# A one-core attention, state-space and expert kernel: its last stages reordered, with eight raw weight buffers and the gate computed on rows before their norm

### What does this kernel compute?

```python
x = x + attention(layernorm(x), ctx)        # one head, 8192 keys, several linear maps
def ssm(x):                                 # on layernorm(x)
    xn = layernorm(x) * ln_g + ln_b
    u, z = split(xn @ in_w.T + in_b)
    y = irfft(rfft(u, 2*L) * rfft(kernel, 2*L))[:L]   # long convolution over the rows
    y = (y * silu(z)) @ out_w.T + out_b
    return clip(y + layernorm(x), -10, 10)
x = x + ssm(x)
def ffn(x):                                 # on layernorm(x)
    sel = argmax(softmax(x @ gate_w + gate_b))        # one of 8 experts per row
    return x @ expert_w[sel] + expert_b[sel]
x = x + ffn(layernorm(x))
```

### Which lines change?

- The split weights that are ready before mixing are four instead of two, and raw weights go through eight buffers instead of four: four buffers of earlier stages are added. SP's order of loads and stores changes with them, and normed rows are stored in halves of a batch.
- The gate's logits are computed from transposed rows that are not normed yet, in plain float32 without splitting; mean and scale are applied to the logits afterwards, with column sums of the gate from a small product.
- ScalarE applies the norm to the rows (scale and shift computed by VectorE) and forms the scaled residual; GpSimd only adds the output bias to it.
- Of the first batch's four inverse-transform tiles two move behind the second batch's spectra; the second batch's inverse transform and the first batch's output product are interleaved. ScalarE rounds the second batch's input only when all four tiles have their bias.

```diff
-EARLY = 2
-RAW = (0, 1, 0, 1, 2, 3, 0, 1, 2, 3, 0, 1, 2, 3, 0)
+EARLY = 4
+RAW = (0, 4, 5, 0, 1, 0, 2, 3, 6, 7, 1, 0, 2, 3, 6)
...
-TAIL_JOBS = (tiles_at(1, "inT0", "pooledT", "inT1") + [f"GT.{n}" for n in range(4)] + tiles_at(1, "x_attn")
-             + tiles("outT") + tiles_at(0, "yT") + tiles_at(1, "normT", "u") + ["z.0@1"] + spectrum_jobs(1) + tiles_at(1, "z")[1:]
-             + tiles_at(0, "x_ssm") + tiles_at(1, "yT", "x_ssm") + tiles_at(0, "ffnT") + tiles_at(1, "ffnT")
-             + ["logits@0", "logits@1", "logit_columns", "ranks", "slots"] + MIX_JOBS)
+TAIL_JOBS = (tiles_at(1, "inT0", "pooledT", "inT1") + [f"GT.{n}" for n in range(4)] + ["gate_sums"] + tiles_at(1, "x_attn")
+             + tiles("outT") + tiles_at(0, "yT")[:2] + tiles_at(1, "normT", "u") + ["z.0@1"] + spectrum_jobs(1)
+             + tiles_at(0, "yT")[2:] + tiles_at(1, "z")[1:] + tiles_at(0, "x_ssm")[:2] + tiles_at(1, "yT")
+             + tiles_at(0, "x_ssm")[2:] + tiles_at(1, "x_ssm") + tiles_at(0, "ffnT") + tiles_at(1, "ffnT")[:2]
+             + ["logits@0"] + tiles_at(1, "ffnT")[2:] + ["logits@1", "logit_columns", "ranks", "slots"] + MIX_JOBS)
...
-        u_hl = [hlA, hlD]
+        u_hl = [hlA, hlB]
         y_hl = [[hlF, hlD], [hlB, hlD]]
         gated_hl = [hlF, hlA]
-        ffn_hl = [hlF, hlB]
-        weights_hl = [hlC, hlD, hlE, hlA, hlF, hlB]
+        weights_hl = [hlC, hlB, hlD, hlF, hlE, hlA]
...
-        raw = [stage[0], stage[1], zT, rows]
+        raw = [stage[0], stage[1], zT, rows, qc1, resid0, xb[:, 0], xb[:, 1]]
...
                     elif n == 1:
                         sp.wait_ge(gated_lo_done[1], T)
+                    elif n in (4, 5):
+                        sp.wait_ge(product_step, PRODUCTS * (TRIPS + 2))
                     else:
-                        sp.wait_ge(filled, JOB["ffnT.3@1"] + 1)
-                        sp.wait_ge(norm_stored, 32)
+                        sp.wait_ge(norm_stored, 16 * B * 2)
+                        sp.wait_ge(x_stored, 16 * B)
...
-            def store_rows(b):
-
-                sp.wait_ge(rows_ready, ROWS[f"ffn@{b}"] + 1)
-                sp.dma_start(mixed_tiles[b][:, :, 0:D], resid[b][:]).then_inc(norm_stored, 16)
+            def store_x(b):
+                evacuated_by(sp, f"x_ssm.3@{b}")
+                sp.dma_start(mixed_tiles[b][:, :, D:2 * D], xb[:, b]).then_inc(x_stored, 16)
+
+            def store_rows(b, half):
+
+                two = slice(2 * half, 2 * half + 2)
+                sp.wait_ge(ffn_rows, T * b + 2 * half + 2)
+                sp.dma_start(mixed_tiles[b][:, two, 0:D], resid[b][:, two]).then_inc(norm_stored, 16)
...
             fixed_load(1)
             fixed_load(2)
+            fixed_load(4)
+            store_x(0)
+            fixed_load(3)
+            store_x(1)
             for b in range(B):
-                evacuated_by(sp, f"x_ssm.3@{b}")
-                sp.dma_start(mixed_tiles[b][:, :, D:2 * D], xb[:, b]).then_inc(x_stored, 16)
-            fixed_load(3)
-            for b in range(B):
-                store_rows(b)
-            fixed_load(4)
-            for g in (5, 6, 7):
-                fixed_load(g)
+                for half in range(2):
+                    store_rows(b, half)
+            fixed_load(5)
+            sp.wait_ge(gathered[2], 16)
+            fixed_load(6)
+            fixed_load(7)
             sp.wait_ge(experts_chosen, 1)
...
+            def sum_gate():
+
+                dst = open_bank("gate_sums")
+                pe.wait_ge(one_ready, 1)
+                pe.wait_ge(in_small, 16 * 3)
+                for t in range(T):
+                    last = nc.tensor.matmul(dst[:, 0:E], one[:].to_broadcast([P, P]), gate_raw[:, t, :],
+                                            start=(t == 0), stop=(t == T - 1))
+                last.then_inc(filled, 1)
...
-                outputs_in_time(0)
+                outputs_in_time(0, range(2))
                 row_transposes("normT.#@1", rows, ROWS["norm@1"])
                 for k in range(T):
                     evacuated_from(f"normT.{k}@1")
                     product(open_bank(f"u.{k}@1")[:], hlA, k, hlB).then_inc(filled, 1)
                 z_tiles(range(1))
                 input_spectra(1)
+                outputs_in_time(0, range(2, T))
                 z_tiles(range(1, T))
+                outputs_by_frequency(1, 0)
                 evacuated_from("outT.3")
-                project_out(0)
-                outputs_by_frequency(1)
-                project_out(1)
-                for b in range(B):
-                    turn_ffn(b)
-                for b in range(B):
-                    gate_logits(b)
+                project_out(0, range(2))
+                outputs_by_frequency(1, 1)
+                project_out(0, range(2, T))
+                project_out(1, range(T))
+                for t in range(T):
+                    turn_ffn(0, t)
+                for t in range(2):
+                    turn_ffn(1, t)
+                gate_logits(0)
+                for t in range(2, T):
+                    turn_ffn(1, t)
+                gate_logits(1)
                 turn_logits()
...
+            def turn_ffn(b, t):
+                dst = open_bank(f"ffnT.{t}@{b}")
+                evacuated_from(f"x_ssm.{t}@{b}")
+                for k in range(T):
+                    last = nc.tensor.transpose(dst[:, k * P:(k + 1) * P], xb[:, b, t, k * P:(k + 1) * P], ident[:])
+                last.then_inc(filled, 1)
 
             def gate_logits(b):
-                pe.wait_ge(gate_ready, 1)
+                dst = open_bank(f"logits@{b}")
                 evacuated_from(f"ffnT.3@{b}")
-                dst = open_bank(f"logits@{b}")
-                for t in range(T):
-                    for a, c in PASSES:
-                        last = nc.tensor.matmul(dst[0:E, :], gate_hl[:, a, t, :], ffn_hl[b][:, c, t, :],
-                                                start=(t == 0 and (a, c) == PASSES[0]),
-                                                stop=(t == T - 1 and (a, c) == PASSES[-1]))
+                for k in range(T):
+                    last = nc.tensor.matmul(dst[0:E, :], gate_raw[:, k, :], spectra[:, T * b:T * b + T, k * P:(k + 1) * P],
+                                            start=(k == 0), stop=(k == T - 1))
                 last.then_inc(filled, 1)
 
...
             def round_inputs(b):
+                if b == 1:
+                    act.wait_ge(u_biased, T)
                 for k in range(T):
                     if b == 0:
                         act.wait_ge(evacuated, EVAC[f"u.{k}@0"])
-                    else:
-                        act.wait_ge(u_biased, k + 1)
...
+            def residual(b):
+
+                if b == 0:
+                    act.wait_ge(x_back[0], 16 * T)
+                    filled_by(act, "normT.3@1")
+                else:
+                    act.wait_ge(gated_lo_done[0], T)
+                for t in range(T):
+                    nc.scalar.activation(resid[b][:, t, :], xb[:, b, t, :], ACT.Identity, scale=rstds[1 + b][:, 0, t:t + 1],
+                                         bias=resid_shift[:, b, t:t + 1]).then_inc(resid_scaled, 1)
+
+            def turned_ffn(b, ts):
+                act.wait_ge(y_lo_done[1], 2 * T)
+                for t in ts:
+                    copy_out(f"ffnT.{t}@{b}", spectra[:, T * b + t, :])
+
+            def normalize_outputs(b):
+                act.wait_ge(ffn_scaled, 1)
+                scales = rstds[0].rearrange("p b t -> p (b t)")
+                for t in range(T):
+                    n = T * b + t
+                    nc.scalar.activation(resid[b][:, t, :], xb[:, b, t, :], ACT.Identity, scale=scales[:, n:n + 1],
+                                         bias=ffn_shift[:, n:n + 1]).then_inc(ffn_rows, 1)
...
-                    filled_by(act, ("z.3@1", "yT.3@1", "x_ssm.3@1", "x_ssm.3@1", "logits@0", "logits@1")[g])
+                    filled_by(act, ("z.3@1", "yT.3@1", "yT.3@1", "x_ssm.3@0", "x_ssm.3@1", "x_ssm.3@1")[g])
...
                 round_jobs("outT.#", outT)
                 round_rows("normT.#@1", hlA)
-                round_gated(0)
+                residual(0)
                 round_inputs(1)
                 gates(1, range(1))
                 copy_spectra(1)
+                round_outputs(0)
+                round_gated(0)
                 gates(1, range(1, T))
-                round_outputs(0)
                 weights(0)
                 round_outputs(1)
+                residual(1)
                 round_gated(1)
                 weights(1)
-                for b in range(B):
-                    round_rows(f"ffnT.#@{b}", ffn_hl[b])
-                for b in range(B):
-                    copy_logits(b)
                 weights(2)
+                turned_ffn(0, range(T))
+                turned_ffn(1, range(2))
                 weights(3)
+                copy_logits(0)
+                turned_ffn(1, range(2, T))
+                normalize_outputs(0)
```

(153 more changed lines are left out.)

1 line of the change is left out of this document (added).

### Where does the old version spend its time?

One profiled execution on the slowest core, in us unless ns is written; L12 is line 12 of the kernel. 1 busy time (PEld: TensorE's weight loads), 2 busy tenths in 40 slices (PEclk: granted clock), 3 DMA queues, 4 the chain that ended last, 5 costly groups with the idle time before them and its releaser, 6 DMA issues.

```text
span 1176.7 us, 16454 instructions
## 1 busy us (share of the span) xinstructions
PE 1105.8 (94%) x4945; PEld 893.7 (76%) x4945; DVE 861.4 (73%) x1787; ACT 513.6 (44%) x1091; POOL 545.1 (46%) x588
## 2 busy tenths in 40 slices
PE   7999999999999999999999999999999999865787
PEld 5787877788888888878878888888888798753554
DVE  7953697899888888865387777777776666995464
ACT  4221164565555555443554454444443523224331
POOL 4702254344444444312367657657656419622222
PEclk9999999999999999999999999999999999976879
DMA  8311578877676775423387668678676410055771
GB/s 281 106 48 36 88 193 203 201 198 190 188 201 180 188 194 163 127 81 72 78 208 203 183 174 218 177 189 204 177 176 185 133 37 1 2 208 207 268 263 36
DMA packets 202198, 184.36 MB, mean 157 GB/s; under 512 B 18160, under 2 KB 147216, under 8 KB 202146
## 3 DMA queue, kind: packets, MB, share of 16 engines
q1 hardware_dynamic: 180930, 141.26, 46.6%
q10 hardware_dynamic: 17856, 32.51, 7.9%
q0 software_dynamic: 3360, 9.97, 2.3%
HBM read 142.77 MB, written 42.73 MB: 158 GB/s over the span
## 4 chain that ended last, share of the span: by engine, by line
PE 73%; DVE 12%; DMA 6%; issue 4%; POOL 2%; ACT 2%; SPq 1%; POOLq 0%; ACTq 0%; DVEq 0%
PE bank L621 36%; PE bank L760 27%; PE bank L809 2%; DMA stage<-in_L_ffn_expert_w_dram 2%; PE bank L629 1%; PE bank L990 1%; DMA zT<-in_L_ffn_expert_w_dram 1%; PE bank L655 1%; PE bank L847 1%; DVE probs L364 1%; DMA resid<-p_rows 1%; DVE h L1420 1%; DMA spectra<-in_ctx_dram 1%; DVE bnst L1398 1%; DMA stage<-in_L_xattn_hW_dram 1%
## 5 line engine op out<-in xcount | busy, mean ns | idle before, releaser
L1135 ACT ACTIVATE probs<-bank,nbias 128x512 f32<-128x512 f32 x128 | 88.2, 689 | 242.8 <-DVE nbias L1546 242.7
L760 PE MATMUL bank<-hl_A,probsT 128*128 128x512 f32 x768 | 191.9, 399 | 2.2 <-issue 2.2
L760 PE MATMUL bank<-hl_F,probsT 128*128 128x512 f32 x768 | 190.4, 397 | 1.9 <-issue 1.6
L621 PE MATMUL bank<-hl_B,hl_D 128*128 128x512 f32 x768 | 185.0, 391 | 4.7 <-POOL hl_B L1934 4.0
L621 PE MATMUL bank<-hl_C,hl_D 128*128 128x512 f32 x768 | 185.3, 390 | 0.0
L1541 DVE TENSOR_REDUCE mx<-bank 128x1 f32<-128x512 f32 x128 | 87.8, 686 | 131.6 <-PE bank L621 131.5
L760 PEld LDWEIGHTS bank<-hl_A,probsT 128*128 128x128 f32 x768 | 145.3, 190 | 37.1 <-issue 2.6
L621 PEld LDWEIGHTS bank<-hl_B,hl_D 128*128 128x128 f32 x768 | 143.8, 188 | 37.7 <-issue 4.8
L760 PEld LDWEIGHTS bank<-hl_F,probsT 128*128 128x128 f32 x768 | 144.1, 188 | 36.6 <-issue 2.0
L621 PEld LDWEIGHTS bank<-hl_C,hl_D 128*128 128x128 f32 x768 | 144.2, 188 | 31.5
L1927 POOL TENSOR_TENSOR hl_F<-stage,hl_F 128x512 fp32r<-128x512 f32 x64 | 84.6, 1321 | 165.2 <-ACT hl_F L1102 165.1
(11 more groups left out here) (415 smaller groups left out, 1884.1 us busy)
## 6 DMA issues: line engine op xcount, KB each, us to landing
p_rows<-probs ACTq DMA_DIRECT2D x124, 256.0 KB, 3.1
stage<-in_ctx_dram SPq DMA_DIRECT2D x112, 256.0 KB, 3.1
spectra<-in_ctx_dram SPq DMA_DIRECT2D x64, 256.0 KB, 5.9
xb<-in_ctx_dram SPq DMA_DIRECT2D x64, 256.0 KB, 5.7
resid<-p_rows SPq DMA_DIRECT2D x248, 64.0 KB, 2.1
stage<-in_L_ffn_expert_w_dram SPq DMA_DIRECT2D x9, 1024.0 KB
h<-p_rows SPq DMA_DIRECT2D x124, 64.0 KB, 2.2
obB<-p_rows SPq DMA_DIRECT2D x124, 64.0 KB, 2.0
```

Of the source, the lines that this page charges most:

```text
L621: last = nc.tensor.matmul(dst, lhs[:, a, t, k * P:(k + 1) * P], rhs[:, c, t, :], start=(t == 0 and (a, c) == PASSES[0]), stop=(t == T - 1 ...
L760: last = nc.tensor.matmul(obank[u % 2][:], probsT[u % 2][:, a, j, :], nat[b][par][:, c, j, :], start=(j == 0 and (a, c) == PASSES[0]), sto ...
L1135: nc.scalar.activation(dst, src, ACT.Exp, bias=nbias[:, q:q + 1], scale=SCALE, accum_out=rsum[:, q:q + 1]).then_inc(probs_ready, 1)
```

### How fast was the old version?

| | before |
|---|---|
| median of 3 executions | 1177.58 us (1174.59 to 1179.32) |
| profiled execution, its own time | 1178.42 us |
| span of the profile | 1176.7 us |
| PE busy | 1105.8 us (94%) |
| DVE busy | 861.4 us (73%) |
| ACT busy | 513.6 us (44%) |
| POOL busy | 545.1 us (46%) |
| chain that ended last | PE 73%, DVE 12%, DMA 6% |

### What was expected?

The prediction took VectorE to set the pace up to the norm, TensorE then to starve before the gate, and the mixing to wait for weights. Gains of 4 + 8 + 22 = 34 us gave 1144 us, range 1134 to 1160.

### Did it help?

The kernel now needs 2.4% less time.

The changed kernel takes 1148.25 us (1147.02 to 1149.98), against 1177.19 us (1174.59 to 1179.32) for the kernel before: 28.9 us less, ratio 0.976 with a 95% interval of 0.9735 to 0.9784. The profiled executions span 1145.3 and 1176.7 us, 31.4 us apart.

The account below looks back on a forecast made before the run.

Parts of the forecast that it names:

- the sum of 34 us: Whole kernel: gains of 4 us for earlier spectra, 8 us for the gate and 22 us for the mixing.
- the mixing of the 15 expert groups: First transposes to last matmul: loads run ahead with eight buffers and four early weights, 88.8 to 66 us, gaining 22.
- the 34 us above the pace: Mixing before the change: 88.8 us against 55 us for fifteen groups at 3.6 us; most of the difference is waiting for weights.
- The 11 us allowed on top: Mixing: added to 55 us for gathers and scatters sharing the queues and slower first groups, giving 66 us.
- The gate ahead of the norm: Last statistics to gate's first step, 16.9 us: raw rows start early, norm leaves the path, about half remains; 8 us gained.
- The earlier spectra: Second batch's spectra pass two inverse-transform tiles, about 5.8 us of TensorE; later rounding and TensorE's order take some back; 4 us gained.
- The forecast way to lose: Loads stay bandwidth-bound, early weights queue behind stores: mixing stays 89 us, gate 10 us longer, 4 us lost, 1187 us; slower 0.04.

### Why was the prediction right, and which terms were off?

The prediction was 1144 us, range 1134 to 1160; 1148.25 us was measured. Its direction and the gain of each of its three parts came out, but one reason, that the norm leaves the path to the gate, did not hold, and the sum of 34 us was 5 us too high: 2.0 us in the mixing, 1.5 us in a stretch without a term, the rest in small amounts.

**The main cause: the mixing of the 15 expert groups, forecast -22 us, measured -20.0 us (88.8 to 68.8 us).** That loads would run ahead was right: from 1094.66 on no wait of ScalarE, which splits the weights, ends with a load any more. With four raw buffers and two weights split beforehand put back, the changed kernel's mixing took 91.6 us and the kernel 1168.6 us. But the reason given, eight buffers and four early weights together, was more than is needed: with four buffers in the late rotation and four early weights the mixing took 69.3 us, with two early weights and more buffers 71.8 us. Counted in the code, either one gives four groups between a buffer's release and its next use, where the kernel before had two, 7.6 us. A load of up to 8.9 us and the splitting behind it did not fit in two.

The 20 us are idle time of TensorE (11.6 us) and its clock (8.4 us less busy for the same 255 matmuls). The prediction had no term for the clock: it put most of the 34 us above the pace down to waiting for weights, but only 18.3 us of the 88.8 were idle, and the rest of the 34 us was slower work. Before, a group's twelve matmuls took 4.58 to 5.46 us behind four of the waits, 5.12 us in the first group and about 3.05 us otherwise. In the slow stretch that is left, right behind a wait, the granted clock was 0.54, close to the lower of its two levels, 1.2 GHz; in the 45.5 us behind it, without a gap, it was 1.00, which is 2.4 GHz. The Trainium skill, page "TensorE: Matmul & The Clock Gate", section "What's actually happening", has the throttled level as the default that activity releases; this trace agrees.

The term of the mixing that was mis-sized is the pace. The prediction took 3.6 us per group from the last four of the kernel before, whose last two have no following transposes; the steady pace is 3.82 us, fifteen of them 57.3 us instead of 55. The 11 us allowed on top, for shared queues and slow first groups, came out at 11.5. Of these, 7.6 us are one wait, for the seventh weight, and the slow group behind it. The weight's load is issued at 1074.99, since SP's program has it behind the third gather, and is 10.15 us long in the chain that ended last. It runs beside other gathers and the next loads, with 365 GB/s in all and the DMA engines at a share of 1.00; the gathers go through GpSimd's queue and the loads through SP's, so it is the rate that they share and not a queue. ScalarE waits 7.57 us for the load. TensorE then waits 5.21 us and runs the next group in 5.45 us. That group uses the third weight, which was split before the mixing: it waits because ScalarE's program copies the group's turned rows only behind the split of the seventh weight. No run issues this load earlier, runs it alone or moves that copy ahead, so what each would save is open.

The chain that ended last, and ScalarE's rows of the timeline, of the changed kernel:

```profile
1069.28 5.68 DMA spectra<-mixed,gather_rows
1074.99 10.15 DMA zT<-in_L_ffn_expert_w_dram
1088.69 5.45 PE bank L1019 x12
```

```profile
1085.15 2.19 ACT L1298 ACTIVATE hl_C<-zT 128x512 fp32r<-128x512 f32 x4 [7.57 <-DMA zT<-in_L_ffn_expert_w_dram]
1087.25 0.57 ACT L1304 ACTIVATE probsT<-bank 128x512 fp32r<-128x512 f32 x1
```

**The gate ahead of the norm, forecast -8 us, measured -7.6 us (16.9 to 9.3 us, from VectorE's last statistics to its first operation on the finished logits).** The forecast was that transposes and the first batch's logits run while VectorE still adds outputs, that the norm leaves the path, and that one batch's share of the chain remains. The early start is shown: with the transposes of the raw rows held until the scales were known, this stretch took 18.9 us and the kernel 1158.4 us. But the norm did not leave the path. The second batch's logits are done at 1050.91, and ScalarE copies them only at 1053.09, because its program applies the norm to the first batch's rows first, and that waits for the scale and shift from VectorE:

```profile
1047.32 3.59 PE L967 MATMUL bank<-spectra,gate_raw 128*8 128x512 f32 x8 [0.89 <-ACT spectra L1200]
...
1050.26 2.93 ACT L1287 ACTIVATE rows<-xb,ffn_shift,rstd 128x512 f32<-128x512 f32 x4 [3.08 <-DVE ffn_shift L1810]
1053.09 0.57 ACT L1204 ACTIVATE h<-bank 8x512 f32<-8x512 f32 x1
1053.71 0.59 PE L977 MATMUL bank<-ident,h 8*128 8x8 f32 x4 [2.46 <-ACT h L1204]
```

So the 9.3 us are the norm's chain, about 2 us of it two operations of VectorE that were held up (last section). Where these were not, with two weights split beforehand, the stretch took 7.0 us. That the forecast's size came out so closely is in part luck. It had no term for what follows. From the gate's first step to the first gathered rows it takes 16.8 instead of 15.3 us. Half a microsecond is the added operations (first step to one-hot table: 1.28 us before, 1.80 us after), 0.9 us is the ranking products between that table and its ranks (1.58 and 2.51 us); the granted clock over the stretch is 0.50, and was 0.59.

**The earlier spectra, forecast -4 us, measured -3.6 us, from the attention output to VectorE's last statistics.** The four tile rows that moved behind the spectra are 5.8 us of TensorE, and the forecast let the later rounding of the input and TensorE's order take 1.8 of them back. The spectra start 4.1 us sooner, counted from the attention output. What took the rest is another wait: TensorE stands 1.58 us for VectorE's remainders of the normed rows, which begin only at 961.04, behind VectorE's gating of the first two tiles. The later rounding cost nothing there, as the spectra's matmuls start at 975.70, where the matmuls ahead of them end (972.79 plus 2.88 us). From the start of the spectra on, VectorE's stretch to the last statistics grew by 0.5 us. With the two tiles put back ahead of the norm, 3.0 us were lost again; the other 0.6 us is not assigned.

The remaining -1.6 us of the profiled pair lie ahead of the attention output, which starts at 941.42 before and at 939.80 after. They are not shown to be the change's: in five more runs of the changed kernel, with edits that act only later, it starts at 942.95 to 945.14, so one run differs from another by more than that. Without the 1.6 us the stages give 29.8 us, near the 28.9 us of the medians. The forecast way to lose, an in-order load queue that holds early weights behind stores, did not show: the six weights loaded ahead of the gathers were all issued by 1056.91, 14 us before the first group.

### What carries over to other kernels?

When a ring of buffers feeds a pipeline, count the steps between the release of a buffer and the use of its next content, multiply by the steady pace, and compare with the load's time from issue to landing plus what must still be done to it. More buffers and an earlier release buy the same steps, so buy them where they are cheap, and expect little more once they suffice. And where the reduction of rows (a norm's mean and scale) can be applied behind a product, start the product on the raw rows; the gain was in starting early, not in doing less. Then look at what the engines' programs put ahead of the last copy: here it was the norm itself, which so stayed on the path.

### What did the runs show of the hardware?

Two integer operations of VectorE on 128 by 8 elements took 1.20 and 1.18 us in the changed kernel, while GpSimd split the fourth weight. Its timeline:

```profile
1043.23 4.95 POOL L1971 TENSOR_TENSOR hl_F<-stage,hl_F 128x512 fp32r<-128x512 f32 x4 [3.00 <-ACT hl_F L1298]
...
1045.57 0.20 DVE L1803 TENSOR_SCALAR var<-mv_out 128x8 f32<-128x8 f32 x1
1045.80 1.20 DVE L1804 TENSOR_SCALAR seed<-var 128x8 int32<-128x8 int32 x1
1047.03 1.18 DVE L1805 TENSOR_SCALAR rstd<-seed 128x8 int32<-128x8 int32 x1
1048.24 0.17 DVE L1807 TENSOR_TENSOR newton<-rstd 128x8 f32<-128x8 f32 x1
```

With only two weights split beforehand nothing runs on GpSimd there, and the same two lines take 0.17 us:

```profile
1049.66 0.17 DVE L1804 TENSOR_SCALAR seed<-var 128x8 int32<-128x8 int32 x1
1049.87 0.17 DVE L1805 TENSOR_SCALAR rstd<-seed 128x8 int32<-128x8 int32 x1
```

Four early weights are not what matters: with the gate's transposes held back, four weights were split beforehand too, but GpSimd began the fourth only at 1058.22, and the two operations took 0.17 us each.

GpSimd's four tiles are 4.95 / 4 = 1.24 us each, so by this estimate their ends lie near 1047.0 and 1048.2, and VectorE's two operations end at 1047.00 and 1048.21: each lasted until a tile of GpSimd was done. The float32 operation ahead of them, 0.20 us instead of 0.17, ends at 1045.77, near the end of a tile too (1045.7 by the same estimate). This holding up is about 2 us on the path to the gate, as ScalarE's norm waits for these operations and the last logits' copy waits for the norm, and accounts for most of the 2.3 us by which the kernel with two weights split beforehand got from the statistics to the gate sooner. The Trainium skill, page "SBUF — State Buffer", section "Who interferes with whom", says that tensor_scalar operations of VectorE can take a second port pair that is shared with GpSimd, and that the later of the two then fully blocks until the other's instruction is over; for the two integer operations this trace agrees.
